# Another order of the steps of two interleaved samples in a decoder layer

### What does this kernel compute?

```python
x = x + _L0_attn_ref(_layernorm(x), WQ, WK, WV, WO)                  # 16 heads of 16, causal
x = x + _L0_xattn_ref(_layernorm(x), ctx, ctx, W_q, b_q, ..., b_o)   # 16 heads of 16
x = x + _L0_ffn_ref(_layernorm(x), wqkv, ..., b2)                    # DEPTH = 2 layers of:
    h = shift_token(x); q, k, v = split(h @ wqkv)                    # 8 heads of 64
    q = l2norm(q) * qs; k = l2norm(k) * ksc; q, k = rotary_xpos(q, k)
    x = x + local_attention(q, k, v) @ wo                            # one window of 128 rows: causal
    h = layernorm(shift_token(x)) * lg + lb
    a, g = split(h @ w1 + b1); x = x + (a * gelu(g)) @ w2 + b2
```

### Which lines change?

Only the text `ORDER` is rewritten. All functions, instructions and waits stay the same, and each engine gets the same set of them, in another order. The diff is cut here to the places that the text below speaks of, line breaks moved to set them beside each other.

```diff
 ORDER = """
-    0: statistics 0, deviations 0; 1: statistics 0; 0: normalise 0; 1: deviations 0; 0: transpose rows 0; 1: normalise 0;
-    0: masks, read rows 0; 1: transpose rows 0; 0: project self values; 1: read rows 0; 0: project self, ...
+    0: statistics 0, deviations 0, normalise 0; 1: statistics 0, deviations 0; 0: transpose rows 0; 1: normalise 0;
+    0: read rows 0, masks; 1: transpose rows 0; 0: project self values; 1: read rows 0; 0: project self, ...
...
-    0: scores 0; 1: self values; 0: maximum 0 0, maximum 0 1; 1: project self; 0: exponentials 0 0, maximum 0 2,
-    maximum 0 3, row sums 0 0; 1: transpose context; 0: normalise probabilities 0 0; 1: self keys, self queries,
-    read context; 0: exponentials 0 1; 1: scores 0; ...
+    0: scores 0, maximum 0 0, maximum 0 1; 1: project self; 0: exponentials 0 0; 1: self values, transpose context,
+    self keys, self queries, read context; 0: exponentials 0 1, maximum 0 2; 1: scores 0; 0: row sums 0 0, ...
...
-    0: add 0; 1: attend 0 0; 0: statistics 1, add bias 0; 1: read transposes 0 3, attend 0 1; 0: deviations 1; ...
+    0: add 0; 1: attend 0 0, read transposes 0 2, read transposes 0 3; 0: statistics 1; 1: attend 0 1; 0: deviations 1; ...
-    1: add 0, statistics 1, add bias 0, deviations 1; 0: maximum 1 0; ...
+    1: add 0, statistics 1, deviations 1; 0: maximum 1 0, add bias 0, maximum 1 1; ...
...
-    0: read outputs 1; 1: transposes 1 1, row sums 1 3, transposes 1 2, read transposes 1 0, normalise probabilities 1 3;
-    0: output projection 1; 1: read transposes 1 1, read transposes 1 2, transposes 1 3; 0: add 1; 1: attend 1 0; ...
+    0: read outputs 1; 1: exponentials 1 3, transposes 1 1, row sums 1 3, read transposes 1 0; 0: output projection 1;
+    1: normalise probabilities 1 3, read transposes 1 1, transposes 1 2, transposes 1 3, read transposes 1 2, attend 1 0;
...
-    0: transpose keys 0, local queries 0, project values 0; 1: key sums 0; 0: local keys 0; 1: key norms 0,
-    rotate queries 0; 0: scores 2, local values 0; 1: add keys 0, add queries 0, query sums 0, normalise keys 0,
-    query norms 0, transpose queries 0; 0: maximum 2 0; ...
+    0: query norms 0, local queries 0, transpose keys 0, local keys 0; 1: rotate queries 0, key norms 0; 0: scores 2;
+    1: query sums 0, add keys 0; 0: project values 0; 1: add queries 0; 0: maximum 2 0; 1: transpose queries 0;
+    0: local values 0; 1: normalise keys 0, query norms 0, local queries 0, transpose keys 0; ...
...
-    0: rotate keys 1, key norms 1; ... 0: query sums 1, query norms 1; ... 0: normalise keys 1, transpose queries 1; ...
+    0: rotate keys 1; ... 0: query sums 1, add queries 1; ... 0: key norms 1; ... 0: transpose queries 1; ...
...
-    1: ... first layer 1 3, gates 1 2, gated 1 2, first layer 1 4, gates 1 3, gated 1 3; 0: second layer 1;
-    1: gates 1 4, gated 1 4, first layer 1 5; 0: last sum 1; 1: gates 1 5, gated 1 5, second layer 1, last sum 1
+    1: ... first layer 1 2, gates 1 1, gated 1 1; 0: second layer 1; 1: gates 1 2, gated 1 2, first layer 1 3;
+    0: last sum 1; 1: first layer 1 4, gates 1 3, gated 1 3, first layer 1 5, ... second layer 1, last sum 1
 """
```

More of the change, by code:

```diff
@@ L56 @@
 ORDER = """
[L57 to L115, removed]
-    maximum 3 1, exponentials 3 0; 0: transposes 3 0, row sums 3 1, normalise probabilities 3 1, transposes 3 1,
@@ L117 @@
-    read transposes 3 0; 1: row sums 3 0, normalise probabilities 3 0; 0: read transposes 3 1; 1: exponentials 3 1;
-    0: attend 3; 1: transposes 3 0; 0: read outputs 3; 1: row sums 3 1, normalise probabilities 3 1, read transposes
-    3 0; 0: output projection 3; 1: local values 1, transposes 3 1; 0: add 3; 1: read transposes 3 1; 0: add bias 3,
-    shift 1, statistics 4; 1: attend 3; 0: deviations 4; 1: read outputs 3; 0: normalise 4, transpose hidden 1; 1:
-    output projection 3; 0: hidden rows 1, first layer 1 0; 1: add 3, add bias 3, shift 1; 0: first layer 1 1; 1:
@@ L122 @@
-    statistics 4; 0: first layer 1 2; 1: deviations 4; 0: gates 1 0, gates 1 1, gated 1 0, gated 1 1, gates 1 2,
-    first layer 1 3; 1: normalise 4; 0: gated 1 2; 1: transpose hidden 1; 0: first layer 1 4, gates 1 3; 1: hidden
-    rows 1; 0: gated 1 3, first layer 1 5, gates 1 4; 1: first layer 1 0; 0: gated 1 4, gates 1 5, gated 1 5; 1:
-    first layer 1 1, gates 1 0, gated 1 0, first layer 1 2, gates 1 1, gated 1 1, first layer 1 3, gates 1 2, gated
-    1 2, first layer 1 4, gates 1 3, gated 1 3; 0: second layer 1; 1: gates 1 4, gated 1 4, first layer 1 5; 0: last
@@ L127 @@
-    sum 1; 1: gates 1 5, gated 1 5, second layer 1, last sum 1
+    0: statistics 0, deviations 0, normalise 0; 1: statistics 0, deviations 0; 0: transpose rows 0; 1: normalise 0;
+    0: read rows 0, masks; 1: transpose rows 0; 0: project self values; 1: read rows 0; 0: project self, self
+    values, transpose context, self keys, self queries; 1: project self values; 0: read context, scores 0, maximum 0
+    0, maximum 0 1; 1: project self; 0: exponentials 0 0; 1: self values, transpose context, self keys, self
@@ new lines @@
+    queries, read context; 0: exponentials 0 1, maximum 0 2; 1: scores 0; 0: row sums 0 0, normalise probabilities 0
+    0, exponentials 0 2, row sums 0 1, maximum 0 3, normalise probabilities 0 1, exponentials 0 3, row sums 0 2; 1:
+    maximum 0 0, maximum 0 1; 0: normalise probabilities 0 2, transposes 0 0, transposes 0 1; 1: exponentials 0 0;
+    0: read transposes 0 0, transposes 0 2, row sums 0 3, read transposes 0 1, attend 0 0, normalise probabilities 0
+    3; 1: exponentials 0 1; 0: read transposes 0 2, attend 0 1; 1: row sums 0 0, maximum 0 2, normalise
@@ new lines @@
+    probabilities 0 0, maximum 0 3; 0: transposes 0 3; 1: exponentials 0 2; 0: rotary factors 0; 1: row sums 0 1,
+    transposes 0 0; 0: context key projection, read transposes 0 3; 1: exponentials 0 3, row sums 0 2, read
+    transposes 0 0, normalise probabilities 0 1; 0: attend 0 2, attend 0 3; 1: normalise probabilities 0 2, row sums
+    0 3, transposes 0 1, normalise probabilities 0 3; 0: read outputs 0; 1: transposes 0 2, read transposes 0 1; 0:
+    output projection 0, rotary factors 1; 1: transposes 0 3; 0: add 0; 1: attend 0 0, read transposes 0 2, read
@@ new lines @@
+    transposes 0 3; 0: statistics 1; 1: attend 0 1; 0: deviations 1; 1: attend 0 2; 0: normalise 1; 1: attend 0 3;
+    0: context keys 0, context keys 1, transpose rows 1, context value projection, read rows 1; 1: read outputs 0;
+    0: cross projection, context values; 1: output projection 0; 0: cross queries, scores 1; 1: add 0, statistics 1,
+    deviations 1; 0: maximum 1 0, add bias 0, maximum 1 1; 1: context value projection; 0: exponentials 1 0; 1:
+    normalise 1; 0: maximum 1 2; 1: transpose rows 1, context key projection, read rows 1; 0: row sums 1 0; 1:
@@ new lines @@
+    context values; 0: normalise probabilities 1 0, exponentials 1 1; 1: cross projection, context keys 0, add bias
+    0, context keys 1; 0: transposes 1 0; 1: cross queries; 0: exponentials 1 2, maximum 1 3; 1: scores 1; 0: row
+    sums 1 1, read transposes 1 0, normalise probabilities 1 1, exponentials 1 3, row sums 1 2, normalise
+    probabilities 1 2; 1: maximum 1 0; 0: row sums 1 3; 1: exponentials 1 0, maximum 1 1; 0: normalise probabilities
+    1 3, attend 1 0; 1: maximum 1 2, exponentials 1 1; 0: transposes 1 1, read transposes 1 1, transposes 1 2,
@@ new lines @@
+    transposes 1 3, read transposes 1 2, attend 1 1; 1: exponentials 1 2, row sums 1 0, row sums 1 1, normalise
+    probabilities 1 0; 0: read transposes 1 3, attend 1 2; 1: maximum 1 3, normalise probabilities 1 1; 0: attend 1
+    3; 1: row sums 1 2, normalise probabilities 1 2, transposes 1 0; 0: read outputs 1; 1: exponentials 1 3,
+    transposes 1 1, row sums 1 3, read transposes 1 0; 0: output projection 1; 1: normalise probabilities 1 3, read
+    transposes 1 1, transposes 1 2, transposes 1 3, read transposes 1 2, attend 1 0; 0: add 1, statistics 2; 1:
@@ new lines @@
+    attend 1 1, read transposes 1 3, attend 1 2, attend 1 3; 0: deviations 2, normalise 2, transpose rows 2; 1: read
+    outputs 1; 0: read rows 2; 1: output projection 1; 0: project keys 0; 1: add 1, statistics 2, deviations 2; 0:
+    project queries 0, key squares 0; 1: normalise 2; 0: rotate keys 0; 1: transpose rows 2; 0: query squares 0, key
+    sums 0; 1: read rows 2; 0: add keys 0; 1: project keys 0; 0: rotate queries 0, key norms 0, query sums 0; 1:
+    project queries 0, key squares 0; 0: add queries 0; 1: key sums 0; 0: normalise keys 0, transpose queries 0; 1:
@@ new lines @@
+    query squares 0, rotate keys 0; 0: query norms 0, local queries 0, transpose keys 0, local keys 0; 1: rotate
+    queries 0, key norms 0; 0: scores 2; 1: query sums 0, add keys 0; 0: project values 0; 1: add queries 0; 0:
+    maximum 2 0; 1: transpose queries 0; 0: local values 0; 1: normalise keys 0, query norms 0, local queries 0,
```

(34 more changed lines are left out.)

### What did one profiled run look like?

One profiled execution on the slowest core, in us unless ns is written; L12 is line 12 of the kernel. 1 busy time (PEld: TensorE's weight loads), 2 busy tenths in 40 slices (PEclk: granted clock), 3 DMA queues, 4 the chain that ended last, 5 costly groups with the idle time before them and its releaser, 6 DMA issues.

```text
span 168.5 us, 3188 instructions; the slowest of 8 cores (165.0 to 168.5 us)
## 1 busy us (share of the span) xinstructions
PE 141.4 (84%) x924; PEld 105.7 (63%) x924; DVE 87.4 (52%) x216; ACT 73.3 (43%) x275; POOL 66.0 (39%) x95
## 2 busy tenths in 40 slices
PE   6979689997898998767785999999965958599993
PEld 5866558885767753434464887776433647498971
DVE  1031759726887729996413263195397402326321
ACT  3022799221996022318962061342318883134410
POOL 5120249923468213996523020048071635231000
PEclk9999999999999999999999699999998799969999
DMA  5898399999820000000000000000000000000001
GB/s 74 239 263 154 80 290 346 300 338 350 334 76 6 0 2 0 0 4 0 0 0 0 4 0 0 0 6 0 2 0 0 0 0 4 0 0 0 6 25 37
DMA packets 6448, 12.39 MB, mean 73 GB/s; under 512 B 1740, under 2 KB 5024, under 8 KB 5920
## 3 DMA queue, kind: packets, MB, share of 16 engines
q1 hardware_dynamic: 5888, 11.40, 21.9%
q10 hardware_dynamic: 544, 0.79, 2.2%
HBM read 11.92 MB, written 0.26 MB: 72 GB/s over the span
## 4 chain that ended last, share of the span: by engine, by line
PE 41%; DVE 15%; ACT 14%; issue 12%; POOL 10%; DMA 4%; DVEq 1%; SPq 0%; POOLq 0%; ACTq 0%
ACT probs L745 11%; PE scores L488 8%; PE outputs L496 7%; PE transposes L436 6%; POOL probs L812 4%; DVE negmax L576 4%; DMA X<-in_x 4%; PE scores L322 3%; PE transposes L488 2%; PE scores L380 2%; POOL rstd L807 2%; DVE pT L638 2%; PE scores L436 2%; PE scores L412 2%; DVE ra L636 2%
## 5 line engine op out<-in xcount | busy, mean ns | idle before, releaser
L812 POOL TENSOR_TENSOR probs<-probs,rec 128x512 f32<-128x512 f32 x24 | 24.9, 1041 | 26.1 <-DVE rec L592 26.1
L488 PE MATMUL scores<-hT,w 128*128 128x128 f32 x128 | 17.5, 286 | 0.7 <-DVE hid L681 0.7
L488 PEld LDWEIGHTS scores<-hT,w 128*128 128x128 f32 x128 | 16.5, 201 | 2.1 <-issue 1.8
L322 PE MATMUL scores<-w_qkv,xL 128*128 128x512 f32 x32 | 14.8, 599 | 0.9 <-ACT xL L716 0.9
L745 ACT ACTIVATE probs<-scores,negmax,rn 128x128 f32<-128x128 f32 x32 | 14.2, 460 | 1.0 <-DVE negmax L586 0.8
L745 ACT ACTIVATE probs<-scores,negmax 128x128 f32<-128x128 f32 x32 | 11.5, 416 | 6.2 <-DVE negmax L576 6.1
L854 POOL TENSOR_TENSOR rn<-ss,minus_half 128x8 f32<-128x8 f32 x8 | 13.4, 1671 | 1.2
L576 DVE TENSOR_REDUCE negmax<-scores 128x4 f32<-128x512 f32 x16 | 10.8, 688 | 4.7 <-PE outputs L380 3.2
L852 POOL TENSOR_SCALAR ss<-ss 128x8 f32<-128x8 f32 x8 | 3.6, 448 | 22.2 <-DVE ss L622 22.2
L496 PE MATMUL outputs<-w,hid 128*128 128x256 f32 (+1 forms) x48 | 11.8, 387 | 0.0
L436 PE MATMUL transposes<-wo_loc,oT 128*128 128x256 f32 x32 | 10.1, 472 | 1.1 <-ACT oT L760 1.1
(11 more groups left out here) (137 smaller groups left out, 312.9 us busy)
## 6 DMA issues: line engine op xcount, KB each, us to landing
w_qkv<-in_w_qkv SPq DMA_DIRECT2D x2, 1536.0 KB, 16.5
w<-in_w SPq DMA_DIRECT2D x2, 1386.0 KB, 20.2
w<-in_w SPq DMA_DIRECT2D x2, 640.0 KB
wo_loc<-in_wo_loc SPq DMA_DIRECT2D x2, 512.0 KB, 17.5
w_cross<-in_w_cross SPq DMA_DIRECT2D x1, 768.0 KB, 10.1
w_self<-in_w_self ACTq DMA_DIRECT2D x1, 512.0 KB, 6.8
X<-in_x SPq DMA_DIRECT2D x2, 128.0 KB, 4.4
w_self<-in_w_self ACTq DMA_DIRECT2D x1, 256.0 KB, 7.1
```

The lines of the kernel that those rows point to most:

```text
L322: last = pe.matmul(bank[:, at:at + width], xT[:, k, :], w[:, k, lo:lo + width], start=k == 0, stop=k == KT - 1)
L488: last = pe.matmul(bank[0:n, at:at + P], w_1[l][:, k, col:col + n], m.hT[:, k, :], start=k == 0, stop=k == KT - 1)
L812: pool.tensor_tensor(m.probs[j][:], m.probs[j][:], m.rec[j][:].unsqueeze(2).broadcast_to([P, QUAD, P]), ALU.mult).then_inc(m.s_normed, 1)
```

### How long did it take before?

| | before |
|---|---|
| time, median of 3 | 172.78 us (172.78 to 173.35) |
| profiled execution, its own time | 170.18 us |
| span of the profiled execution, slowest core | 168.5 us |
| spans of the 8 cores | 165.0 to 168.5 us |
| busy: PE, PE weight loads | 141.4 us (84%), 105.7 us (63%) |
| busy: DVE, ACT, POOL | 87.4 us (52%), 73.3 us (43%), 66.0 us (39%) |
| chain that ended last | PE 41%, DVE 15%, ACT 14%, issue 12%, POOL 10%, DMA 4% |
| HBM read | 11.92 MB, nearly all in the first 50 us |

### Faster or slower?

The edit cost 2.5% of the run time.

The kernel became slower: 175.01 us (median of 4) against 173.06. The ratio is 1.0253, with a 95% interval of 1.0205 to 1.0302; it is taken over fast executions only, which for the kernel before means about 170.7 us (175.01 / 1.0253), so it is larger than 175.01 / 173.06 = 1.011. The profiled execution took 174.87 us itself, with a span of 173.2 us on its slowest core (170.0 to 173.2 over the eight).

A forecast was written before the change was run, and what follows sets the result against it. No single engine was taken to bound the kernel; samples chained through in-order queues block each other. Gains of 0.77 + 0.4 + 1.15 = 2.3 us, two thirds kept as 1.6, gave 172.78 - 1.6 = 171.2 us, range 169.3 to 173.2.

The forecast's parts named there:

- can only shorten such blocking: Whole kernel: the reorder removes and adds no work, so it can only shorten waits in queues run in program order.
- three gains of 2.3 us: Three moves on the chain that ended last: 0.77 + 0.4 + 1.15 = 2.3 us, two thirds kept, given as 1.6 us.
- The bias addition out of the way of the variance step: Self stage, GpSimd: the 0.66 us bias addition directly ahead of the variance step comes later; gain 0.77 us start to start.
- Sample 0's output projection of the cross stage ahead of two transposes of sample 1: Cross stage, TensorE: projection queued ahead of the two last transposes; gain 0.4 us, half of the projection's 0.87.
- Sample 0's local maximum ahead of sample 1's key normalisation: VectorE: sample 0's first local maximum goes ahead of that 1.15 us step; sample 0 gains about 1.15 us, sample 1 loses 0.61.
- TensorE nearly full from 86 us on: From 86 us TensorE is nearly full and sample 1 pays part back, so two thirds of the gain is kept.
- The head gains nothing: Head: no gain, since TensorE still transposes sample 1's rows before its first projection, which the late second landing still sets.
- The last stretch changes little: Last stretch, 18.17 us of matmuls in 21.00: little change, since moving sample 0's second layer leaves the same matmuls.
- The way to the other side: First local stage: scores before value projection leave a TensorE hole, clock falls longer; 174.3 us. Slower by over 0.5%: chance 0.15.

### Why was the prediction wrong?

The forecast was 171.2 us, a gain of 1.6 us; measured was a loss, 175.01 us and a ratio of 1.0253. The main cause is that the new order puts steps of sample 0 on VectorE behind steps of sample 1. Two copies of sample 1's transposed probabilities stand ahead of sample 0's statistics of the cross stage, and sample 1's maxima ahead of two of sample 0's reciprocals of row sums, one in each local stage. With only these moves made in the old order the kernel took 1.0110 of the time before (1.0067 to 1.0153). In its trace the time from sample 0's residual addition of the self stage to the last sum of all was 2.9 us longer, out of the 3.6 us that the whole change costs there. With only these moves undone in the new order, that time fell by 2.8 of the 3.6 us, and the ratio was 1.0105 (1.0046 to 1.0165). VectorE is busy for only 50% of the span, and none of its work was added.

The granted TensorE clock is not the main cause. Over the executions compared it was 0.967 in the mean for the kernel after and 0.973 to 0.974 for the kernel before; yet cores of the two kernels that were both granted 0.97 still differed by 3.4 us in span, 171.5 against 168.1.

The wait is handed on to other engines. GpSimd, which makes the variance step, idled 1.75 us for the delayed statistics, and TensorE then transposed later. The Trainium skill, in "PSUM — Partial Sum Buffer", section "Engine vs sequencer instructions", calls the queues of ScalarE, VectorE and GpSimd strict FIFO. The trace agrees: a copy whose input was ready at 32.87 us ran at 34.19 us, since VectorE was held for 1.17 us by the addition queued ahead of it.

In the points below, the lag of a step is how much later it started in the kernel after, as the mean of eight cores.

Point by point:

- **The change "can only shorten such blocking", since it removes and adds no work.** This is the step that failed, and with it the sum (three gains of 2.3 us, cut to two thirds, which is 1.5 rather than 1.6), which gave no price to the steps moved back on VectorE. A list of the same steps can lengthen blocking as easily, and the diff showed it: two copies of sample 1 written between sample 0's addition and its statistics. These cost 1.00 us: put back alone, they brought sample 0's addition of the cross stage 1.00 us earlier; moved alone, they made it 0.98 us later. Sample 0's two reciprocals started 1.1 and 2.5 us after their row sums were there, 0.4 and 0.1 us in the kernel before; put back alone, they brought the last sum about 1.1 us nearer to the self stage, with a standard error of about half of that. I looked up what each move brought forward and not what it pushed back.
- **The bias addition out of the way of the variance step, 0.77 us.** It brought 0.32 us, and not by the wait named. The variance step started 0.34 us after VectorE had started the last step of the statistics, in both kernels, so the bias addition, which ran on GpSimd while VectorE made the statistics, did not delay it. What became shorter is the time from the variance step to the reciprocal root behind it, for sample 0 0.7 us with the bias addition just ahead (in all three kernels run that way) and 0.4 us without (in the other five); why is not shown. In the same place the two copies cost 1.0 us.
- **Sample 0's output projection of the cross stage ahead of two transposes of sample 1, 0.4 us.** The projection did start earlier against the rest: its lag was 1.3 us where its input's was 2.2. But the residual addition, which reads it, stayed in VectorE's queue behind the copy of one of those transposes, and its lag was 2.2 us. Nothing was gained there.
- **Sample 0's local maximum ahead of sample 1's key normalisation, 1.15 us.** The maximum came forward, its lag falling from 2.2 to 0.5 us. The exponentials behind it did not. ScalarE still had a copy of sample 0's values and one of sample 1's queries ahead of them, and in the new order the value projection had moved back on TensorE, so the first of these copies waited for it. The reciprocal of the row sums lagged 2.0 us again. These lines of the kernel after show it, VectorE first and then ScalarE:

```profile
77.01 0.68 DVE L576 TENSOR_REDUCE negmax<-scores 128x4 f32<-128x512 f32 x1
77.86 0.37 DVE L586 TENSOR_TENSOR negmax<-negmax,rn 128x4 f32<-128x4 f32 x1 [0.17 <-DVE negmax L576]
```

```profile
78.57 0.59 ACT L776 COPY Vl<-outputs 128x512 f32<-128x512 f32 x1 [4.90 <-PE outputs L322]
79.08 0.59 ACT L780 COPY qTl<-scores 128x512 f32<-128x512 f32 x1
79.56 0.47 ACT L745 ACTIVATE probs<-scores,negmax,rn 128x128 f32<-128x128 f32 x1
```

- **TensorE nearly full from 86 us on, so that a third of any gain is lost there.** It was busy for 69.18 of the 82.50 us that remain of the span before, 84% as in the mean of the whole, and it took up nothing of the slip: the lag of 3.0 and 3.5 us at the additions of the first local stage had become 4.3 us at the end. The row of the kernel before:

```profile
86.00:168.50 82.50, 69.18 (x420) 53.39 (x420) 35.17 (x94) 30.16 (x81) 23.44 (x29) 0.94 0.01 4
```

- **The head gains nothing.** Right: the lag behind the first projection was 0.15 us.
- **The last stretch changes little.** Right for the end: sample 0's last sum lagged only 2.5 us, 1.6 less than the addition before it, sample 1's the full 4.3, and the kernel ends with sample 1's.
- **The way to the other side**, 174.3 us, named a hole in TensorE in the first local stage, by the value projection's new place, and a lower clock. The sign came out, and the main cause is another: the moves that were undone and made alone are on VectorE. Parts of it were seen. The trace shows that the late value projection took away the gain of the earlier maximum, as said above. The granted clock had a mean of 0.970 over the cores of the profiled execution after and 0.976 before. With levels of 1.2 and 2.4 GHz that is 6.0% of 173 us at the lower level against 4.8% of 168, about 2.3 us more, and so at most about 1.2 us of lost matmul time, an estimate from those means.

What stays open is the rest, 1 to 2 us of the span. The traces show two places. From sample 0's first maximum to its addition of the self stage the fastest core took 15.19 us before and 15.71 after; there VectorE copies sample 1's keys ahead of sample 0's third maximum, and sample 0's first reciprocal lags 1.0 us. From the addition of the self stage to that of the cross stage 0.43 us remain when the two copies are put back, though the bias addition gives 0.32; there the lag of ScalarE's exponentials grows from 1.4 to 2.2 us in three steps. None of these was undone by itself, and some of the rest may be the clock.

### What carries over to other kernels?

When interleaved streams share in-order queues, judge a reorder by two lists: what each moved step now waits behind, and what the step that reads it waits behind. A step brought forward gains only if the queue ahead of its reader moves too; here three such gains, forecast at 2.3 us, came to 0.3 us. And a step that a chain of waits shows has only the cost by which it delays the next one: the bias addition stood on the chain for 0.66 us and delayed the variance step by nothing. A short step on the chain (a reciprocal of 0.18 us, a statistic of 0.43 us) was better placed ahead of the other stream's copies and reductions here, idle as its engine is on average.

### What did the runs show of the hardware?

The landing of the small loads varies much. GpSimd's rotary factors wait for them, and the wait was 0 to 1.2 us on the cores of the kernel after. With the statistics and the reciprocals put back in the new order, one core waited 7.56 us, in an execution left out of the ratio:

```profile
27.23 1.04 POOL L812 TENSOR_TENSOR probs<-probs,rec 128x512 f32<-128x512 f32 x1 [0.22 <-DVE rec L592]
35.83 0.32 POOL L842 TENSOR_TENSOR rots<-rot,qks 128x64 f32<-128x64 f32 x1 [7.56 <-DMA b<-in_b]
```

That core's span was 176.2 us, where the other seven had 165.6 to 170.0. Sample 1's probabilities and sample 0's variance step stand in GpSimd's queue behind this wait, so one late landing is handed on like any other block.
